# A convolution in blocks of sixteen features, and a second layer spread over the end of the first

## The chip, the cores and the metric

The kernel runs on one core of a Trainium2 chip. The metric is the device time of one execution in microseconds (us), lower is better. The engines are TensorE (PE, matmuls; PEld are its weight loads), VectorE (DVE), ScalarE (ACT), GpSimd (POOL) and SyncE (SP, which issues the transfers).

## The reference

Two layers are applied to x of 64 batches x 32 channels x 512 features (2048 rows of 512). Each has a conditional part that works on the channels of a batch, and a feed-forward part that works on the features of a row, and the result of each pair is added to its residual.

```python
# layer 0, conditional: a mixture of eight 32x32 matrices per batch
att = softmax(gelu(gelu(emb @ W0 + b0) @ W1 + b1) @ W2 + b2)
mixed = einsum('boi,bih->boh', einsum('bk,koi->boi', att, w8), x) + (att @ bias_k)[:, :, None]
# layer 0, feed-forward, with dequantized 4-bit weights (512 -> 1792 -> 512)
x1 = x + dot(silu(dot(mixed, gate)) * dot(mixed, up), down)
# layer 1, conditional: a convolution of nine taps along the 512 features, four channel groups of eight
conv = conv1d(x1, weight, padding=4, groups=4) + einsum('nd,od->no', cond, c_weight)[:, :, None] + fside[None, :, None]
# layer 1, feed-forward: a dense 512x512 layer with a low-rank part per eight batches, and a shared one
out = x1 + conv @ kernel + bias + lora_B @ (lora_A @ conv) + shared_B @ (shared_A @ conv)
```

Products that need float32 accuracy are made of three matmuls of a faster type (`F32R`), from a high part (a rounded copy) and a low part (what is left): high x high, high x low and low x high. So every tile that feeds a product gets a "hi" copy, mostly by ACT, and a "lo" subtraction, by DVE or POOL.

## The kernel before, in words

The 2048 rows are four token blocks (`TB`) of 512 tokens (16 batches each). A step `u` is one of 56 units (`UNITS`): token block u // 14 and one of 14 slices of 128 hidden features. In a step PE makes four groups of gate and four of up (`project`, two matmuls each) and four tiles of `down` (`down`, two matmuls each) of the unit three steps earlier (`LAG`). ACT takes group 0 (`first_group`), silu, the high part of the product and two of the down tiles (`scale_down`); DVE adds groups 1 to 3 of gate and up (`add_group`) and two of the down tiles (`add_down`), eight additions in a step; POOL multiplies, makes the low part of the product and adds the two down tiles that ACT scaled. In the last token block the second layer begins: a list of offsets (`TURN_AT`, `CONV_AT`, `CTX_AT`, `BACK_AT`, `AX_AT`, `LIN_AT` ...) says at which step each piece stands, and the steps run on past 56 without gate and up. Every engine walks the same steps, and within a step its own written order is its queue.

PSUM is a ring of eight banks in the order of `ring_order`: a tile takes the bank of the tile eight places before, once an engine has freed it (`claim`, `freed`).

The second layer goes through 16 groups `q`. Before, a group is four batches: the residual of 128 features-by-phase rows is turned in blocks of 32x32 (`turn`, DVE, L959), so that rows hold (phase of the feature, channel) and the columns of a batch hold the features a phase apart; ACT makes the high part (`turned_hi`, L648) and POOL the low one (`turned_lo`, L840) in a tile with a column of padding on each side; the convolution is nine matmuls (`convolve`, L459: three shifts of a column x three products of parts); ACT adds the context per batch (`add_ctx`, L669, four pieces); DVE turns the result back (`turn_back`, L968); ACT and DVE make the parts of the input of the dense layer (`back_in_hi` L658, `back_in_lo` L973). After four groups a token block is complete: twelve matmuls give the low-rank product "ax" (`lora_down`, L496), whose parts ACT and DVE make (L690 to L692, L1003), and four output tiles "lin" of 12 + 3 matmuls follow (`linear`, L508 and L516), each finished by DVE (`finish`, L1014) and stored. `gate_a` (L472) and `gate_b` (L481) select the low-rank matrices of the batches. `select_gates` (L943, L948) and the splits of `kernel` (L698, L845) are further preparation.

The stretch before step 0 (attention, zero points, first mixing) takes about 18 us; a few matmuls without use (`keep_busy`, L396) fill PE's waits there.

Of the kernel before, what the change touches and what calls it, by code (L numbers as in the profile page):

```python
# [8 lines left out]
ALU = mybir.AluOpType  # L9
# [30 lines left out]
LORA_A_AT, LORA_B_AT = UNITS - 8, UNITS  # L40
KERNEL_AT = (UNITS - 8, UNITS - 7, UNITS + 1, UNITS + 2)
TURN_AT = UNITS - 5
SPLIT_AT = TURN_AT + 1
CONV_AT = TURN_AT + 2
CTX_AT = TURN_AT + 3
BACK_AT = TURN_AT + 4
SHARED_AT = UNITS + 2
AX_AT = UNITS + 3
LIN_AT = UNITS + 4
# [4 lines left out]
START = dict(w0=128, emb=B, b0=1, w1=128, b1=1, w2=KX, b2=KX, cw=128, fside=1, sel=128, own=B // 4, one=B)  # L54
CONV_W = 3 * P
# [14 lines left out]

def second_layer(v):

    out = []
    if 0 <= v - LORA_A_AT < PH:
        out.append((("lora_a", v - LORA_A_AT), "dve2"))
    if v == LORA_B_AT:
        out.append((("lora_b", 1), "dve2"))
    if 0 <= v - LIN_AT < TB * C:
        out.append((("lin", *divmod(v - LIN_AT, C)), "dve2"))
    if v >= AX_AT and (v - AX_AT) % C == 0 and (v - AX_AT) // C < TB:  # L80
        out.append((("ax", (v - AX_AT) // C), "dve2"))
    if 0 <= v - CONV_AT < NQ:
        out.append((("conv", v - CONV_AT), "act2"))
    return out


def ring_order():
# [18 lines left out]
    add("dve", "ctx")  # L106
    codes(1)
    add("att", "att")
    codes(3 * AHEAD)
    for c in range(G):  # L110
        add("dve", "mix", 0, c)
    for u in range(STEPS):
        tb, it = divmod(u, IT)
        if u == LORA_B_AT:
            add("dve2", "lora_b", 0)
# [17 lines left out]
def ffn_block_kernel(nc, start, keep, conv, codes, zeros, x_rows, x_phase, k_raw, lora_a, lora_b, shared, out):  # L133
    ring = ring_order()
    place = {tile: n for n, (tile, _) in enumerate(ring)}
    turns = {"act": 0, "dve": 0, "act2": 0, "dve2": 0, "att": 0}
# [5 lines left out]
    with ExitStack() as ctx:  # L142
# [20 lines left out]
        convw = sb("convw", [P, 2, 3 * P], F32R)  # L163
# [5 lines left out]
        ctxb = sb("ctxb", [P, B])  # L169
# [19 lines left out]
        conv_f = load[:, 512:512 + CONV_W]  # L189
# [23 lines left out]
        def k_f(k):  # L213
            return load[:, (0, 1536, 1024, 2048)[k]:(0, 1536, 1024, 2048)[k] + 512]
        la_f = load[:, 2048:4096].rearrange("p (k n) -> p k n", k=4)
        lb_f = la_f
        shb_f = load[64:96, 3072:3584]
# [3 lines left out]
        ar = wgu[:, 0:3072].rearrange("p (h k t r) -> p h k t r", h=2, k=PH, t=TB)  # L221
        cin = wgu[:, 7168:9248].rearrange("p (s h b m) -> p s h b m", s=2, h=2, b=QB)
        kr = wgu[:, 3072:7168].rearrange("p (h k c m) -> p h k c m", h=2, k=PH, c=C)
        br = wd[0:96, 2048:6144].rearrange("p (t h c m) -> p h t c m", h=2, t=TB, c=C)
        turned = load[:, 4096:4608]
        couts = (load[:, 512:1024], load[:, 4608:5120])
        backs = (load[:, 1536:2048], load[:, 0:512])
# [12 lines left out]
        staged = part  # L240
# [6 lines left out]
        k_in, la_in, lb_in, shared_in = sem("k_in"), sem("la_in"), sem("lb_in"), sem("shared_in")  # L247
        k_rest_in = [sem(f"k_in{k}") for k in range(1, PH)]
        stored = [sem(f"stored{i}") for i in range(3)]
        filled = sem("filled")  # L250
        freed = {name: sem(f"freed_{name}") for name in ("act", "dve", "act2", "dve2", "att")}
# [17 lines left out]
        pads = sem("pads")  # L269
        ax_pads = sem("ax_pads")  # L270
# [4 lines left out]
        sh_hi, sh_lo, sh_b_lo = sem("sh_hi"), sem("sh_lo"), sem("sh_b_lo")  # L275
# [48 lines left out]
        def _(sp):  # L324
# [39 lines left out]
            sp.wait_ge(conv_lo, 1)  # L364
            sp.dma_start(k_f(0), k_raw[:, 0:512]).then_inc(k_in, 16)
            for k in range(1, PH - 1):
                sp.dma_start(k_f(k), k_raw[:, 512 * k:512 * (k + 1)]).then_inc(k_rest_in[k - 1], 16)
            sp.wait_ge(agg_ready, TB)
            sp.dma_start(sha_f.rearrange("p k r -> p (k r)"), shared[:, H:]).then_inc(shared_in, 16)
            is_filled(sp, "lora_a", PH - 1)  # L370
            sp.dma_start(lb_f, lora_b).then_inc(lb_in, 16)
            is_filled(sp, "lora_b", 1)
            sp.dma_start(shb_f, shared[64:96, 0:H]).then_inc(shared_in, 16)
            sp.dma_start(k_f(PH - 1), k_raw[:, 512 * (PH - 1):512 * PH]).then_inc(k_rest_in[PH - 2], 16)
# [9 lines left out]
        def _(pe):  # L384
# [65 lines left out]

            def convolve(q):
                t = claim("conv", q)
                if q == 0:
                    pe.wait_ge(conv_lo, 1)
                pe.wait_ge(turn_lo, q + 1)
                n = 0
                for j in range(3):
                    for w, x in ((0, 0), (0, 1), (1, 0)):
                        last = pe.matmul(t, convw[:, w, j * P:(j + 1) * P], cin[:, q % 2, x, :, j:j + P],  # L459
                                         start=(n == 0), stop=(n == 8))  # L460
                        n += 1
                last.then_inc(filled, 1)
# [12 lines left out]
            def gate_b(half):  # L475

                t = claim("lora_b", half)
                if half == 0:
                    pe.wait_ge(lb_in, 16)
                for n in range(4):  # L480
                    last = pe.matmul(t, gsel(n)[:, half * P:(half + 1) * P], lb_f[:, n, :],  # L481
                                     start=(n == 0), stop=(n == 3))
                last.then_inc(filled, 1)

            THREE = ((0, 0), (0, 1), (1, 0))
# [15 lines left out]
            def linear(tb, c):  # L501
# [9 lines left out]
                if c == 0:  # L511
                    is_freed(pe, "ax", tb)
                    is_freed(pe, "lora_b", tb // 2)
# [8 lines left out]
            for (kind, *at), _ in ring:  # L522
# [16 lines left out]
                elif kind == "ctx":  # L539
                    pe.matmul(claim("ctx")[:, 0:B], first("cw"), first("emb"),  # L540
# [661 lines left out]
```

## Time and profile before

| | us |
|---|---|
| median of 3 runs (lowest, highest) | 472.36 (472.18, 473.74) |
| the profiled execution, whole | 473.16 |
| its span in the profile | 471.4 |
| PE busy | 463.3 (2051 matmuls) |
| DVE busy | 393.2 |
| POOL busy | 341.1 |
| ACT busy | 284.4 |

The span is what the trace of the execution covers; the whole time has 1.76 us around it. Busy time is a union of the instructions' durations, and matmuls overlap in it, so a PE that is busy all the time is not proof that it runs at its best: the distance between the starts of neighbouring groups says how fast it goes.

### The profile page before, as it was taken

Reading aid. Unit: us, or ns where it says so; the run is one execution under the profiler, and the core shown is the slowest. Engines: PE = TensorE matmul, PEld = TensorE weight load, DVE = VectorE, ACT = ScalarE, POOL = GpSimd, SP = SyncE. Lnnn points to the kernel's source line nnn. Section 1 sums busy time; section 2 is a strip of 40 time slices with the busy share of each in tenths; the row PEclk is TensorE's granted clock in tenths of the full one; section 3 lists DMA queues with packets and bytes.
Section 4 is the critical chain, followed back from the end, with each engine's and each line's share of the span. In section 5 each row is a group of like instructions: output and inputs, shape, how many; then the busy total and the mean of one; then the engine's idle time right before and its main releaser. Section 6 shows DMA issues by size and latency. Waiting matters only on the chain.

```text
span 471.4 us, 6778 instructions
## 1 busy us (share of the span) xinstructions
PE 463.3 (98%) x2051; PEld 373.3 (79%) x2051; DVE 393.2 (83%) x598; ACT 284.4 (60%) x529; POOL 341.1 (72%) x276
## 2 busy tenths in 40 slices
PE   8999999999999999999999999999999989999997
PEld 6877788878887888888788888888786668787875
DVE  3899999899999889999998999999986886454431
ACT  5567776767667766666766666675685763433210
POOL 2559999869999978999988899999896982121000
PEclk9999999999999999999999999999999989999999
DMA  8574535150000002000000300000100001111112
GB/s 316 183 249 142 202 108 186 83 196 1 1 1 1 2 0 91 0 2 0 0 2 23 141 0 1 1 1 12 79 2 0 28 2 45 46 45 45 46 46 88
DMA packets 11316, 28.45 MB, mean 60 GB/s; under 512 B 1264, under 2 KB 1776, under 8 KB 10000
## 3 DMA queue, kind: packets, MB, share of 16 engines
q1 hardware_dynamic: 11136, 27.76, 16.7%
q8 instruction: 16, 0.26, 0.2%
q10 hardware_dynamic: 144, 0.26, 0.1%
q14 instruction: 20, 0.16, 0.1%
HBM read 23.82 MB, written 4.19 MB: 59 GB/s over the span
## 4 chain that ended last, share of the span: by engine, by line
PE 88%; issue 4%; POOL 3%; DVE 2%; ACT 2%; ACTq 0%; POOLq 0%; DVEq 0%
PE psum L435 38%; PE psum L447 19%; PE psum L508 9%; PE psum L459 6%; PE psum L420 3%; PE psum L496 3%; PE psum L516 2%; PE psum L408 2%; POOL acc L817 2%; PE psum L481 1%; PE psum L396 1%; PE psum L405 1%; PE psum L424 1%; PE psum L472 1%; POOL hid L823 1%
## 5 line engine op out<-in xcount | busy, mean ns | idle before, releaser
L435 PE MATMUL psum<-mixed,wgu 128*128 128x512 f32 x896 | 245.3, 392 | 0.2
L925 DVE SCALAR_TENSOR_TENSOR acc<-psum,kc,acc 128x512 f32<-128x512 f32 x336 | 234.4, 742 | 6.7 <-ACT acc L604 3.5
L435 PEld LDWEIGHTS psum<-mixed,wgu 128*128 128x128 f32 x896 | 167.0, 188 | 37.9 <-ACT part L616 1.2
L835 POOL TENSOR_TENSOR resid<-resid,part 128x512 f32<-128x512 f32 x112 | 145.8, 1302 | 4.2 <-ACT part L616 3.4
L447 PE MATMUL psum<-hid,wd 128*128 128x512 f32 x448 | 137.4, 391 | 0.0
L604 ACT ACTIVATE acc<-psum,kc 128x512 f32<-128x512 f32 x112 | 76.3, 684 | 67.9 <-PE psum L435 54.3
L447 PEld LDWEIGHTS psum<-hid,wd 128*128 128x128 f32 x448 | 84.0, 188 | 18.7 <-issue 0.5
L817 POOL TENSOR_TENSOR acc<-acc 128x512 f32<-128x512 f32 x56 | 74.2, 1325 | 32.8 <-ACT acc L596 30.8
L936 DVE SCALAR_TENSOR_TENSOR resid<-psum,kc,resid 128x512 f32<-128x512 f32 x112 | 82.6, 740 | 3.0 <-PE psum L447 3.0
L616 ACT ACTIVATE part<-psum,kc 128x512 f32<-128x512 f32 x112 | 76.0, 681 | 2.8 <-PE psum L447 2.8
L823 POOL TENSOR_TENSOR hid<-acc,hid 128x512 fp32r<-128x512 f32 x56 | 73.0, 1303 | 1.5 <-ACT hid L609 1.5
L840 POOL TENSOR_TENSOR wgu<-load,wgu 128x512 fp32r<-128x512 f32 x16 | 20.7, 1293 | 42.4 <-ACT wgu L648 42.4
L609 ACT ACTIVATE hid<-acc 128x512 fp32r<-128x512 f32 x56 | 35.4, 633 | 22.3 <-POOL acc L817 22.2
L508 PE MATMUL psum<-mixed,wgu 128*128 128x512 f32 x192 | 46.4, 390 | 0.0
L508 PEld LDWEIGHTS psum<-mixed,wgu 128*128 128x128 f32 x192 | 36.0, 188 | 8.0
L596 ACT ACTIVATE acc<-acc 128x512 f32<-128x512 f32 x56 | 35.0, 625 | 4.4 <-DVE acc L925 4.2
L459 PE MATMUL psum<-wgu,convw 128*128 128x512 f32 x144 | 37.0, 401 | 0.2 <-POOL wgu L840 0.2
L669 ACT ACTIVATE load<-psum,ctxb 128x128 f32<-128x128 f32 x64 | 18.2, 368 | 31.3 <-PE psum L459 31.3
L459 PEld LDWEIGHTS psum<-wgu,convw 128*128 128x128 f32 x144 | 27.1, 189 | 7.6 <-issue 1.1
L973 DVE TENSOR_TENSOR mixed<-load,mixed 128x512 fp32r<-128x512 f32 x16 | 15.1, 943 | 21.4 <-ACT mixed L658 21.4
L1014 DVE SCALAR_TENSOR_TENSOR part<-psum,kc,resid 128x512 f32<-128x512 f32 x16 | 11.8, 737 | 14.8 <-PE psum L516 14.7
L420 PEld LDWEIGHTS psum<-blocks,load 128*128 128x128 f32 x128 | 16.8, 191 | 1.1
(105 smaller groups left out, 326.7 us busy)
## 6 DMA issues: line engine op xcount, KB each, us to landing
load<-codes SPq DMA_DIRECT2D x22, 256.0 KB, 3.0
resid<-codes SPq DMA_DIRECT2D x20, 256.0 KB, 3.6
load<-x_rows SPq DMA_DIRECT2D x4, 1024.0 KB, 6.2
resid<-x_phase SPq DMA_DIRECT2D x4, 1024.0 KB, 6.3
out<-part SPq DMA_DIRECT2D x16, 256.0 KB, 2.0
load<-lora_a SPq DMA_DIRECT2D x1, 1024.0 KB, 4.7
load<-k_raw SPq DMA_DIRECT2D x4, 256.0 KB, 5.8
load<-lora_b SPq DMA_DIRECT2D x1, 1024.0 KB, 4.7
```

Of the source, the lines that this page charges most:

```text
L435: last = pe.matmul(t, wgu_v[:, it, kind, g, :], mixed_v[:, tb % 2, half, g, :], start=(half == 0), stop=(half == 1))
L447: last = pe.matmul(t, wd_v[:, it, c, :], hid[:, u % HBUF, half, :], start=(half == 0), stop=(half == 1))
L459: last = pe.matmul(t, convw[:, w, j * P:(j + 1) * P], cin[:, q % 2, x, :, j:j + P], start=(n == 0), stop=(n == 8))
L508: pe.matmul(t, kr[:, w, k, c, :], lin_in[:, tb % 2, x, k, :, :].rearrange("p b o -> p (b o)"), start=(n == 0), stop=False)
L604: act.activation(acc[:, u % 2, kind, :], bank(name, u, 0), ACT.Copy, scale=sgu[:, u % IT, kind, 0:1]).then_inc(freed["act"], 1)
L609: act.activation(hid[:, u % HBUF, 0, :], acc[:, u % 2, 1, :], ACT.Copy).then_inc(hid_hi, 1)
L616: act.activation(part[:, n % 3, :], bank("down", u, c), ACT.Copy, scale=sd[:, c, u % IT:u % IT + 1]).then_inc(freed["act"], 1)
L817: pool.tensor_tensor(acc[:, u % 2, 1, :], acc[:, u % 2, 0, :], acc[:, u % 2, 1, :], ALU.mult).then_inc(prod_done, 1)
L823: pool.tensor_tensor(hid[:, u % HBUF, 1, :], acc[:, u % 2, 1, :], hid[:, u % HBUF, 0, :], ALU.subtract).then_inc(hid_lo, 1)
L835: pool.tensor_tensor(r, r, part[:, n % 3, :].rearrange("p (b o) -> p b o", b=BB), ALU.add).then_inc(added, 1)
L925: dve.scalar_tensor_tensor(a, bank(name, u, g), sgu[:, u % IT, kind, g:g + 1], a, ALU.mult, ALU.add).then_inc(freed["dve"], 1)
L936: dve.scalar_tensor_tensor(r, bank("down", u, c).rearrange("p (b o) -> p b o", b=BB), sd[:, c, it:it + 1], r, ALU.mult, ALU.add).then_inc( ...
```

## The change

The convolution is cut another way. Rows of a turned tile are now sixteen neighbouring features x eight channels, one channel group of a whole token block (a group `q` is token block q // 4, channel group q % 4), and the 512 columns are 16 batches x 32 blocks of sixteen features. Nine taps reach four features into the blocks on either side. So one 128x128 matrix (three products of parts: three matmuls) covers the taps inside a block, and a second tile, `around`, holds in its four times 32 rows the four features before and the four after, high and low parts (two matmuls). Five matmuls a group instead of nine. ACT fills `around` by four more copies of 32 partitions, two from the turned tile and two from the low part that POOL wrote. The feature order of weights, residual and output is changed on the host to fit.

The second layer is spread: block 0 is turned at steps 44, 46, 48, 50 instead of 51 to 54, the others from 53 on; ax and lin begin three steps earlier (56 and 57). The lora_b product is in quarters, the kernel is loaded into its own space and split at steps 50 to 54. `add_ctx` goes from ACT to DVE as one addition of a broadcast context; the low part of the way back is DVE's for q < 4 and POOL's from q = 4 on, behind `turned_lo` in POOL's step; `backs` are two buffers there. Tiles of the ring that `conv`, `ax` and `lin` use have counters of their own.

```diff
-LORA_A_AT, LORA_B_AT = UNITS - 8, UNITS
-TURN_AT = UNITS - 5
-SPLIT_AT = TURN_AT + 1
-CONV_AT = TURN_AT + 2
-CTX_AT = TURN_AT + 3
-BACK_AT = TURN_AT + 4
-AX_AT = UNITS + 3
-LIN_AT = UNITS + 4
+LORA_A_AT, LORA_B_AT = UNITS - 11, (UNITS - 6, UNITS - 4, UNITS - 3, UNITS - 2)
+KERNEL_LO_AT = (UNITS - 6, UNITS - 4, UNITS - 3, UNITS - 2)
+SHARED_AT = (UNITS - 2, UNITS + 2, UNITS + 6, UNITS + 10)
+FIRST_TURN = UNITS - 12
+AX_AT = UNITS
+LIN_AT = UNITS + 1
+def turn_step(q):
+    return FIRST_TURN + 2 * q if q < NG else UNITS - 7 + q
+def back_step(q):
+    return turn_step(q) + (5 if q < NG else 4)
 def second_layer(v):
+    for q in at(v, lambda q: turn_step(q) + 3):
+        out.append((("conv", q), "conv"))
...
             def convolve(q):
-                pe.wait_ge(turn_lo, q + 1)
-                for j in range(3):
-                    for w, x in ((0, 0), (0, 1), (1, 0)):
-                        last = pe.matmul(t, convw[:, w, j * P:(j + 1) * P], cin[:, q % 2, x, :, j:j + P], ...)
+                pe.wait_ge(turn_lo, q + 1)
+                for n, (w, x) in enumerate(THREE):
+                    pe.matmul(t, convw[:, w, g * P:(g + 1) * P], main_rows(q, x), start=(n == 0), stop=False)
+                pe.wait_ge(around_hi, q + 1)
+                pe.wait_ge(around_lo, q + 1)
+                for w in range(2):
+                    last = pe.matmul(t, convw[:, w, (NG + g) * P:(NG + g + 1) * P], around(q),
+                                     start=False, stop=(w == 1))
...
             def turned_hi(q):
+                act.activation(main_rows(q, 0), turned[q % 2], ACT.Copy).then_inc(turn_hi, 1)
+                act.activation(places(around(q, slice(0, 32)))[:, :, 0:S - 1], places(turned[q % 2][0:32, :])[:, :, 1:S], ACT.Copy)
+                act.activation(places(around(q, slice(96, 128)))[:, :, 1:S], places(turned[q % 2][96:128, :])[:, :, 0:S - 1],
+                               ACT.Copy).then_inc(around_hi, 1)
+            def around_low(q):
+                act.wait_ge(turn_lo, q + 1)
+                act.activation(places(around(q, slice(32, 64)))[:, :, 0:S - 1], places(main_rows(q, 1)[0:32, :])[:, :, 1:S], ACT.Copy)
+                act.activation(places(around(q, slice(64, 96)))[:, :, 1:S], places(main_rows(q, 1)[96:128, :])[:, :, 0:S - 1],
+                               ACT.Copy).then_inc(around_lo, 1)
...
 @@ block.scalar, second_layer_last(v) @@
+                for q in at(v, lambda q: turn_step(q) + 2):
+                    around_low(q)
+                for q in at(v, back_step):
+                    if q >= NG:
+                        back_in_hi(q)
+                for q in at(v, lambda q: turn_step(q) + 1):
+                    turned_hi(q)
...
 @@ block.gpsimd, after add_down(u - LAG, 1) in a step @@
+                for q in at(u, lambda q: turn_step(q) + 1):
+                    turned_lo(q)
+                for q in at(u, back_step):
+                    if q >= NG:
+                        back_in_lo(q)
...
 @@ block.vector, second_layer_first(v) @@
+                for q in at(v, lambda q: turn_step(q) + 4):
+                    add_ctx(q)
+                    turn_back(q)
 ...
@@ block.vector, second_layer_last(v) @@
+                for q in at(v, back_step):
+                    if q < NG:
+                        back_in_lo(q)
+                for q in at(v, turn_step):
+                    turn(q)
                 if at_step(v, LIN_AT, TB * C):
                     finish(*divmod(v - LIN_AT, C))
...
+            def add_ctx(q):
+                is_filled(dve, "conv", q)
+                if q:
+                    dve.wait_ge(back_done, q)
+                dve.tensor_tensor(places(couts), places(bank("conv", q)),
+                                  ctxb[:, g, tb * BB:(tb + 1) * BB].unsqueeze(2).to_broadcast([P, BB, S]),
+                                  ALU.add).then_inc(freed["conv"], 1)
...
                 if (it, kind) == (1, 2):
-                    keep_busy(t, 5)
+                    keep_busy(t, 2)
```

## Rows read from the trace of the kernel before

**Rows 1.** The page's first part: busy time, share and instructions of an engine.
```profile
PE 463.3 (98%) x2051; PEld 373.3 (79%) x2051; DVE 393.2 (83%) x598; ACT 284.4 (60%) x529; POOL 341.1 (72%) x276
```
**Rows 2.** Windows of 20 us: busy per engine (instructions), granted clock, DMA share, GB/s.
```profile
280.00:300.00 20.00, 20.00 (x90) 16.57 (x89) 19.89 (x32) 12.85 (x22) 18.48 (x15) 1.00 0.00 1
...
380.00:400.00 20.00, 20.00 (x84) 15.87 (x83) 15.02 (x21) 8.93 (x23) 9.47 (x7) 0.95 0.07 27
...
420.00:440.00 20.00, 20.00 (x88) 15.90 (x88) 8.98 (x15) 7.47 (x20) 2.39 (x2) 1.00 0.11 41
```
**Rows 3.** Timeline of steady steps: start us, us, engine, line, merged count.
```profile
282.14 0.75 DVE L936 SCALAR_TENSOR_TENSOR resid<-psum,kc,resid 128x512 f32<-128x512 f32 x1
...
286.35 1.07 PE L435 MATMUL psum<-mixed,wgu 128*128 128x512 f32 x4
...
287.58 0.74 DVE L936 SCALAR_TENSOR_TENSOR resid<-psum,kc,resid 128x512 f32<-128x512 f32 x1
...
196.76 2.71 DVE L925 SCALAR_TENSOR_TENSOR acc<-psum,kc,acc 128x512 f32<-128x512 f32 x4
...
202.03 2.71 DVE L925 SCALAR_TENSOR_TENSOR acc<-psum,kc,acc 128x512 f32<-128x512 f32 x4
```
**Rows 4.** Timeline around select_gates, DVE and PE.
```profile
299.12 0.21 DVE L943 TENSOR_TENSOR kc<-kc 128x64 f32<-128x64 f32 x1
...
300.46 2.72 DVE L925 SCALAR_TENSOR_TENSOR acc<-psum,kc,acc 128x512 f32<-128x512 f32 x4
...
305.41 1.18 PE L435 MATMUL psum<-mixed,wgu 128*128 128x512 f32 x4
```
**Rows 5.** The chain that ended last, second layer: start us, us, what.
```profile
357.11 3.43 PE psum L481 x8
...
388.72 2.13 PE psum L459 x9
390.86 2.76 PE psum L508 x12
394.31 2.11 PE psum L459 x9
```
**Rows 6.** Timeline of PE before and after ax(0), and its last group.
```profile
373.96 2.36 PE L459 MATMUL psum<-wgu,convw 128*128 128x512 f32 x9 [0.21 <-POOL wgu L840]
378.66 4.52 PE L496 MATMUL psum<-mixed,wgu 128*96 128x512 f32 x12 [2.34 <-issue]
383.03 2.27 PE L459 MATMUL psum<-wgu,convw 128*128 128x512 f32 x9
...
467.27 0.86 PE L516 MATMUL psum<-hid,wd 96*128 96x512 f32 x3
```
**Rows 7.** Timeline of the start: the matmuls without use before the first mixing.
```profile
11.94 1.97 PE L396 MATMUL psum<-onesr 128*128 128x512 f32 x5
```
**Rows 8.** Groups by line and shape: count | busy us, mean ns | idle before.
```profile
L959 DVE STREAM_TRANSPOSE load<-resid 128x512 f32<-128x512 f32 x16 | 11.1, 695 | 5.2 <-POOL wgu L840 5.2
L917 DVE TENSOR_TENSOR mixed<-psum,mixed 128x512 fp32r<-128x512 f32 x16 | 11.0, 690 | 6.7 <-ACT mixed L591 6.7
...
L472 PE MATMUL psum<-kc,load 128*128 128x64 f32 x32 | 4.0, 268 | 0.0
...
L692 ACT ACTIVATE hid<-psum 32x512 fp32r<-32x512 f32 x4 | 2.4, 589 | 0.0
...
L979 DVE TENSOR_TENSOR wgu<-psum,wgu 128x256 fp32r<-128x256 f32 x4 | 1.6, 412 | 0.0
```
**Rows 9.** Timeline of parts on the way back: beside POOL's work, and alone.
```profile
381.42 1.66 DVE L973 TENSOR_TENSOR mixed<-load,mixed 128x512 fp32r<-128x512 f32 x1
...
406.07 0.62 ACT L648 ACTIVATE wgu<-load 128x512 fp32r<-128x512 f32 x1
406.20 0.69 DVE L973 TENSOR_TENSOR mixed<-load,mixed 128x512 fp32r<-128x512 f32 x1 [4.82 <-ACT mixed L658]
406.77 1.20 POOL L840 TENSOR_TENSOR wgu<-load,wgu 128x512 fp32r<-128x512 f32 x1 [6.87 <-ACT wgu L648]
```

More of the change, by code:

```diff
@@ L449, in down, with context @@
                 last.then_inc(filled, 1)
+            THREE = ((0, 0), (0, 1), (1, 0))
             def convolve(q):
                 t = claim("conv", q)
+                g = q % NG
                 if q == 0:
-                    pe.wait_ge(conv_lo, 1)
+                    pe.wait_ge(conv_lo, 4)
                 pe.wait_ge(turn_lo, q + 1)
-                n = 0
-                for j in range(3):
-                    for w, x in ((0, 0), (0, 1), (1, 0)):
-                        last = pe.matmul(t, convw[:, w, j * P:(j + 1) * P], cin[:, q % 2, x, :, j:j + P],
-                                         start=(n == 0), stop=(n == 8))
-                        n += 1
+                for n, (w, x) in enumerate(THREE):
[5 more added lines that the diff above has]
+                                     start=False, stop=(w == 1))
+                last.then_inc(filled, 1)
+            def context():
+                t = claim("ctx")
+                pe.wait_ge(cw_ready, 1)
+                for g in range(NG):
+                    last = pe.matmul(t[:, g * B:(g + 1) * B],
+                                     part[:, 0, g * P:(g + 1) * P], first("emb"), start=True, stop=True)
                 last.then_inc(filled, 1)
@@ L539, in _ @@
                 elif kind == "ctx":
-                    pe.matmul(claim("ctx")[:, 0:B], first("cw"), first("emb"),
-                              start=True, stop=True).then_inc(filled, 1)
+                    context()
                 elif kind == "att":
@@ L677, in lora_a_hi, with lora_b_hi @@
                                ACT.Copy).then_inc(la_hi, 1)
-            def lora_b_hi(half):
-                is_filled(act, "lora_b", half)
+            def lora_b_hi(quarter):
+                is_filled(act, "lora_b", quarter)
+                half, cols = divmod(quarter, 2)
                 for h in range(2):
-                    last = act.activation(br[0:64, 0, 2 * half + h, :, :].rearrange("p c m -> p (c m)"),
-                                          bank("lora_b", half)[64 * h:64 * h + 64, :], ACT.Copy)
+                    last = act.activation(br[0:64, 0, 2 * half + h, 2 * cols:2 * cols + 2, :].rearrange("p c m -> p (c m)"),
+                                          bank("lora_b", quarter)[64 * h:64 * h + 64, 0:H // 2], ACT.Copy)
                 last.then_inc(lb_hi, 1)
@@ L871, in _ @@
                     pool.wait_ge(ab_lo, tb + 2)
+                if u in (UNITS, UNITS + 1):
+                    pool.wait_ge(added, (u - LAG) * POOLED)
+                    pool.wait_ge(turn_lo, len([q for q in range(NQ) if turn_step(q) + 1 < u]))
+                    lora_pads(u - UNITS)
                 if 1 <= u <= UNITS:
@@ L1047, in _ @@
             dve.tensor_copy(identr[:, :], ident).then_inc(zeros_ready, 1)
-            for (kind, *at), _ in ring[:place["gate", 0, 0]]:
-                if kind == "zero" and at[1] < 2 and at != [0, 0]:
-                    split_codes(*at)
+            for (kind, *of), _ in ring[:place["gate", 0, 0]]:
+                if kind == "zero" and of[1] < 2 and of != [0, 0]:
+                    split_codes(*of)
+                elif kind == "ctx":
+                    is_filled(dve, "ctx")
+                    dve.tensor_tensor(ctxb[:, :, :], bank("ctx")[:, 0:NG * B].rearrange("p (g b) -> p g b", g=NG),
+                                      first("fside").unsqueeze(2).to_broadcast([P, NG, B]), ALU.add)\
+                       .then_inc(freed["ctx"], 1)
                 elif kind == "logit":
```

341 lines of the change are left out of this document (169 added, 172 removed).

## The prediction

> **What bounds the kernel now.** I read the page's busy shares first, then the windows by stage, then the timelines of single stretches. The shares name TensorE (PE), busy 98% of the span [rows 1], but a share is a mean over unlike stages. The windows separate them [rows 2]. From 280 to 300 us (steady steps of the first layer) PE and DVE are full and POOL has 18.5 of 20 us. From 420 to 440 us (the second layer) PE is still full while DVE does 9.0 and POOL 2.4. So there are two regimes: up to step 55 three engines are nearly level, and after it PE alone is the bound.
>
> The steady regime in numbers: one step is 287.58 - 282.14 = 5.44 us from one addition of the last down product to the next [rows 3], which is 24 matmuls of 0.227. DVE, when it is behind, does its eight additions in 202.03 - 196.76 = 5.27 us [rows 3]. So DVE has 0.17 us of slack in a step: whatever is added to DVE there, and not to PE, soon counts. POOL's four operations (an L817, an L823 and two L835) are of the same order. How far DVE may fall behind is seen at select_gates: it holds DVE from 299.12 to 300.46 (1.34 us), and PE hardly notices (its next slow group is 1.18 where 1.07 is normal) [rows 4]. I take 1.2 us as what PE tolerates.
>
> The second layer in numbers, from the chain that ended last [rows 5]: a convolution of nine matmuls 2.13, the twelve of a linear 2.76, and one step 394.31 - 388.72 = 5.59, which leaves 0.70 for the linear's last three. The twelve of lora_down ("ax") are as many as a linear's first, 2.76. One place is not full: the convolution at 373.96 is followed by ax(0) only at 378.66, 4.70 later instead of 2.13, and the twelve of ax(0) then take 383.03 - 378.66 = 4.37 instead of 2.76 [rows 5, 6]. That is 2.57 us of waiting (ax(0) waits for the fourth low part, DVE's L973) and 1.6 us of slow matmuls after it; the granted clock of 380 to 400 us is 0.95 [rows 2], so part of it ran at 1.2 GHz instead of 2.4. Last, PE ends at 467.27 + 0.86 = 468.13, and a finish and a store follow to 471.4 [rows 6]; the change leaves these.
>
> **The change part by part.**
>
> *Matmuls removed.* Sixteen convolutions go from nine to five: 64 matmuls at 2.13 / 9 = 0.237 are 15.1 us, all on PE, which bounds the stage where most of them lie. The lora_b product is cut in four instead of two with the same columns, so nothing. At the start, three idle-filling matmuls go (1.97 / 5 = 0.39 each, 1.2 us [rows 7]) and a context product of four times 64 columns comes before the first mixing (priced by lora_a's L472, also four of 64 columns: 4.0 us over four tiles, so 1.0 [rows 8]). Both lie where PE waits for DVE's blocks anyway, so I take 0, with bounds of -1.2 and +1.0. A POOL copy at the start (L840 has the size: 1.2 to 1.3) lies in POOL's idle time before attention.
>
> *Work moved into the steady steps.* The four groups of token block 0 now turn at steps 44, 46, 48, 50, are added and turned back at 48, 50, 52, 54, and get their low part on DVE at 49, 51, 53, 55; turns of block 1 follow at 53 to 55, lora_a at 46 to 49, lora_b quarters at 51, 53, 54, 55. Prices for DVE [rows 8]: a turn or a turn back 0.70 (L959; 0.66 behind other work), lora_a's low part 0.41 (L979; 0.33 behind other work, with the same discount), a lora_b quarter twice that (0.66), add_ctx like L917 (from PSUM and SBUF, 0.69; 0.65). The low part is less certain: L973 takes 0.69 at 406.20, where POOL stands still, and 1.66 at 381.42, beside POOL's work [rows 9]. POOL is busy in steps 49 to 55, so I take 1.4 and keep 0.69 and 1.66 as ends. PE gets a convolution (5 x 0.237 = 1.18) at 47, 49, 51, 53, lora_a (1.0) at 45 to 48 [rows 8] and a lora_b quarter (two halves of 3.43 [rows 5], so 1.72) at 50, 52, 53, 54.
> The Trainium skill (SBUF — State Buffer, "SBUF: two separate sides") says that VectorE instructions with two SBUF inputs and GpSimd ones take one shared port pair in turn, the loser blocked for a whole instruction; the trace agrees (1.66 against 0.69). With a whole block the estimate is 0.69 + 1.20 = 1.9 for each low part, and the sum below would be 2 us worse.
> DVE's load less PE's, step by step: 43 +1.2 (select_gates now stands here), 44 +0.8 (turn and memsets), 45 -1.2, 46 -0.2, 47 -2.0, 48 +1.2, 49 +0.4, 50 +0.1, 51 +0.7, 52 -0.5, 53 -0.35, 54 +1.0, 55 +0.5 before its low part. Running these up from 0, not below -1.0 and with 1.2 tolerated, PE loses 0.75 at 44, 0.2 at 51, 0.15 at 54 and 0.5 at 55: 1.6 us. Bounds: 0 (the cheap low part and more tolerance) and 4 (the dear one, less tolerance). ACT's extra copies there (0.59 for 32 partitions [rows 8], 0.62 for 128 [rows 9]) stay within ACT's idle time (12.85 of 20 us busy [rows 2]), except at 54 and 55, where they delay silu but not yet a product that PE waits for. The weights of the convolution are now split in four pieces at steps 28 to 31, each about 0.2 over DVE's slack: 0.8 in all, under the tolerance, so 0 (up to 1.5 if POOL collides).
>
> *The wait before ax(0).* It stands at step 56 now. The old wait and slow matmuls go: -2.57 - 1.6 = -4.2. What is late next is the same thing, the fourth low part: in the steady steps DVE ends a step 2.0 us after PE begins the next (287.58 + 0.74 = 288.32 against 286.35 [rows 3]), here it is up to 1.5 later, and the low part ends at about +4.8, while PE, after eight matmuls of down (1.85, at 0.23 each) and a convolution (1.18), asks for it at +3.0. So 1.9 us come back. Nearest to it is the wait of 2.57 that was followed by the slow twelve, so I add 1.6: 3.5 us. Bounds 0 and 4.2.
>
> *ax(1) and ax(2).* In the tail a step is 1.18 + 2.76 + 0.70 = 4.64 instead of 5.59. DVE's queue ties the way back to PE: add_ctx(q) stands behind the finish of the step before, which waits for PE's linear. From the end of that linear: finish 0.75 (like the additions of rows 3), add_ctx 0.69, turn back 0.70, high part on ACT 0.64, and then POOL, whose queue has turned_lo ahead of the new back_in_lo; turned_lo waits for turned_hi, which ACT does after the high part. So instead of one low part (1.20 [rows 9]) a turned_hi (0.63), a turned_lo (1.20) and the low part (1.20) follow, with hand-overs of about 0.08 (ACT ends at 406.07 + 0.62 = 406.69, POOL starts at 406.77 [rows 9]): the low part is there at about 6.05. PE has a convolution and a linear in between, 4.64. Each of these two waits is new: 1.45, together 2.9. Had DVE kept the low part, 0.69 would follow at once and hide. For ax(3) no turned_lo is queued, so the low part comes at 4.35, but PE has one linear alone (3.45): 0.9. I take no fall of the clock for these three: the rows have a gap of 0.21 before the convolution at 373.96, which then ran at its usual pace, and the one of 2.57, which did not [rows 6]; 1.45 lies about midway, and the forecast leaves the fall to rival B. With a fall each is 1.6 more.
>
> *Sum.* Against the profiled time of 473.16 (span 471.4 and 1.76 around it): -15.1 - 4.2 + 1.6 + 3.5 + 2.9 + 0.9 = -10.4, so 462.8. The median of the three runs is 472.36, 0.8 lower: 462.0.
>
> **The rivals.**
> *A: the waits hide.* If DVE is not behind at step 55 and the chain is shorter than I add it up, 3.5 + 2.9 + 0.9 fall away: 454.7. For it: the tail leaves ACT, DVE and POOL mostly idle. Against it: the order of POOL's queue is written down.
> *B: the clock falls at every ax.* Three times 1.6 is 4.8: 466.8 with the clock alone, and with the upper bound of 4 for the steady steps 462.0 + 4.8 + 2.4 = 469.2. For it: the slow twelve of ax(0) before. Against it: the waits are shorter.
> The Trainium skill (TensorE: Matmul & The Clock Gate, Part 1) says that the array falls to half its clock once it has been idle and gets it back after sustained work; the trace agrees at ax(0) alone, and by that rule three shorter waits need not cost a fall.
> *C, the other side: ScalarE becomes the bound of the tail.* Each group now needs four ACT copies of 32 partitions and 496 elements, besides two of 0.64. At 0.59 each [rows 8] ACT has 3.64 in a step of 4.64, and about 0.34 more for its share of ax. The rows have no copy that moves data between partitions with gaps. From about 0.75 each ACT passes PE (4 x 0.75 + 1.62 = 4.64); at 0.95 it adds 0.8 in each of some 13 steps, and the 10.4 are gone; at 1.1 it adds 1.4, which makes 462.0 + 18 = 480. Then the five matmuls do not shorten the steps, and the change does not do what it says.
>
> **How the numbers follow.** A measurement of this kernel tells about 0.3% (1.4 us) from no change. Forecast (457.5 to 465.5) 0.55; A (under 457.5) 0.17; B (465.5 to 470.9) 0.16; C 0.12, of which 0.05 falls within 0.3% and 0.07 above. So faster 0.88, same 0.05, slower 0.07. The range leaves out some 0.15 above and 0.05 below: 454.5 to 468.5, which holds the ends of the unknown prices (4 against 1.6, 0 against 3.5) singly.
>
> **What would show it.** Five PE records in a convolution of about 1.18; steps of 4.64 in the tail; waits before ax of 1.9, 1.45, 1.45 and 0.9 with POOL's back_in_lo as the last releaser for the last three; DVE without idle time from step 43 to 55, and PE losing about 1.6 there. The prediction is wrong if the steps of the tail are longer than 5 us (C), if PE runs through ax(1) and ax(2) (A), or if the windows there grant under 0.95 (B).

## The result and the profile after

The changed kernel takes 467.84 us (median of 4 runs, 467.48 to 468.13); the kernel before takes 473.0 beside it. The ratio is 0.9891, 95% interval [0.9869, 0.9913]: 5.2 us saved where 462.0 us (10.4 saved) was forecast. The profiled execution is one of 467.48 with a span of 465.7. First the busy shares of the page (they answer [rows 1]) and three windows of 20 us (busy per engine, granted clock, DMA share, GB/s; they answer [rows 2]).

```profile
PE 450.4 (97%) x2006; PEld 361.5 (78%) x2006; DVE 396.8 (85%) x614; ACT 308.0 (66%) x539; POOL 356.2 (76%) x289
```
```profile
280.00:300.00 20.00, 19.74 (x89) 15.23 (x88) 19.78 (x36) 14.49 (x26) 19.51 (x15) 1.00 0.00 1
...
340.00:360.00 20.00, 18.12 (x79) 14.17 (x77) 18.20 (x28) 14.40 (x27) 15.42 (x13) 1.00 0.01 2
...
420.00:440.00 20.00, 18.52 (x82) 14.67 (x81) 9.29 (x15) 10.24 (x18) 7.09 (x6) 1.00 0.13 50
```

The window of 340 to 360 is the one to look at: PE, DVE and POOL all work less than in 280 to 300, in steps that got more work. When three engines all idle at once, they may be waiting for each other. To see where the time went, the span is cut at three marks that every trace has, the silu of a step on ACT. These are the marks of the changed kernel (start us, us, engine, line):

```profile
196.46 0.62 ACT L646 ACTIVATE acc<-acc 128x512 f32<-128x512 f32 x1
...
284.25 0.62 ACT L646 ACTIVATE acc<-acc 128x512 f32<-128x512 f32 x1
...
373.48 0.63 ACT L646 ACTIVATE acc<-acc 128x512 f32<-128x512 f32 x1
```

They belong to steps 28, 43 and 55. The third column is what the prediction's own prices make of a stretch: nothing new before step 43; 12 x 5.44 + 4 x 1.18 + 4 x 1.0 + 4 x 1.72 + 1.6 = 82.5 from 43 to 55; the rest of its 461.0 after that. The last column is the best kernel of the experiments below.

| stretch, us | before | forecast | after | all orders changed |
|---|---|---|---|---|
| start to silu(28) | 195.60 | 195.6 | 196.46 | 195.90 |
| silu(28) to silu(43) | 86.54 | 86.5 | 87.79 | 88.51 |
| silu(43) to silu(55) | 73.40 | 82.5 | 89.23 | 83.46 |
| silu(55) to the end | 115.86 | 96.4 | 92.22 | 89.53 |
| span | 471.4 | 461.0 | 465.7 | 457.4 |

The miss of 4.7 us is +0.9, +1.3, +6.7 and -4.2. So the loss is mostly in steps 44 to 55, and the tail came out better than forecast. The +0.9 is not shown to be the change's: up to step 28 the code is the same in the experiments below but for the one with five idle-filling matmuls, and silu(28) stands between 195.57 and 196.82 there. The tail first, in PE's timeline (it answers [rows 5]):

```profile
390.78 0.85 PE L499 MATMUL psum<-wgu,convw 128*128 128x512 f32 x3
391.46 0.62 PE L503 MATMUL psum<-wgu,convw 128*128 128x512 f32 x2
391.92 2.88 PE L559 MATMUL psum<-mixed,wgu 128*128 128x512 f32 x12
394.64 0.86 PE L567 MATMUL psum<-hid,wd 96*128 96x512 f32 x3
395.33 0.85 PE L499 MATMUL psum<-wgu,convw 128*128 128x512 f32 x3
```

A convolution is 391.92 - 390.78 = 1.14, and a step 395.33 - 390.78 = 4.55 (forecast 1.18 and 4.64). The four products ax, each with the wait ahead of it in brackets (they answer [rows 6]):

```profile
374.35 2.98 PE L547 MATMUL psum<-mixed,wgu 128*96 128x512 f32 x12 [0.50 <-issue]
...
401.53 2.99 PE L547 MATMUL psum<-mixed,wgu 128*96 128x512 f32 x12 [1.48 <-POOL mixed L903]
...
424.22 2.99 PE L547 MATMUL psum<-mixed,wgu 128*96 128x512 f32 x12 [1.49 <-DVE load L1037]
...
445.17 2.99 PE L547 MATMUL psum<-mixed,wgu 128*96 128x512 f32 x12 [0.87 <-POOL mixed L903]
```

From where PE would have begun without a wait (the length of the group ahead, start to start, taken from an undisturbed step) the gaps are 0.65, 1.65, 1.65 and 1.04. The third bracket names DVE's add_ctx (L1037), which ended at 424.13, but by the code ax(2) needs the low part that POOL's back_in_lo (L903) finished 0.05 us earlier (422.83 + 1.25 = 424.08), and a bank; which of the two ended the wait, the run that moves back_in_lo alone decides below. None of the four waits was followed by slow matmuls: the twelve take 2.98 to 2.99 each time, and the granted clock is 1.00 in every window after 20 us, the upper of the two levels (2.4 GHz).

Now steps 44 to 55. The table of waits of 280 to 380 us has, among others, these two lines (us in total, times, longest):

```profile
DVE acc L993 <- PE psum L473: 4.6, 7, 1.9
PEld psum L473 <- DVE load L1037: 4.1, 4, 1.8
```

DVE waits for PE and PE for DVE. One such place, the timeline around the first convolution:

```profile
308.62 0.61 PE L503 MATMUL psum<-wgu,convw 128*128 128x512 f32 x2
...
309.36 0.75 DVE L1004 SCALAR_TENSOR_TENSOR resid<-psum,kc,resid 128x512 f32<-128x512 f32 x1
...
312.01 0.75 DVE L993 SCALAR_TENSOR_TENSOR acc<-psum,kc,acc 128x512 f32<-128x512 f32 x1 [1.91 <-PE psum L473]
...
312.68 0.68 DVE L1037 TENSOR_TENSOR load<-psum,ctxb 128x512 f32<-128x512 f32 x1
...
313.42 0.73 PE L473 MATMUL psum<-mixed,wgu 128*128 128x512 f32 x2 [0.53 <-DVE load L1037]
```

The convolution's tile is complete at 308.62 + 0.61 = 309.23, and DVE is free at 310.1. But the next entry of DVE's queue is the addition of gate group 1 of the new step (L993), which PE delivers only at 312.0. So add_ctx (L1037), which would free the convolution's bank, starts at 312.68, 2.6 us after it could. PE meanwhile walks on through the ring of eight banks, comes to the tile that needs this bank, and stands. It happens again with lora_a's tiles (L1058: four waits of weight loads, 1.9 us) and with three of the four quarters of lora_b (L1067: 2.0 us).

The Trainium skill (PSUM — Partial Sum Buffer, "Engine vs sequencer instructions") says that the queues of VectorE, ScalarE and GpSimd are strictly first in, first out. The trace agrees: add_ctx had all it needed for 2.6 us and did not pass the addition ahead of it.

### The profile page after: what moved, and what is told of

It reads as the page before. It is cut to its first block and busy times, and to the rows that moved or that the text cites. A ratio compares the mean times of both kernels' runs of the same rounds, so it can differ in the third digit from the quotient of the medians.

```text
span 465.7 us, 6764 instructions
## 1 busy us (share of the span) xinstructions
PE 450.4 (97%) x2006; PEld 361.5 (78%) x2006; DVE 396.8 (85%) x614; ACT 308.0 (66%) x539; POOL 356.2 (76%) x289
## 5 line engine op out<-in xcount | busy, mean ns | idle before, releaser
L473 PE MATMUL psum<-mixed,wgu 128*128 128x512 f32 x896 | 249.0, 394 | 3.8 <-DVE load L1037 2.3
L993 DVE SCALAR_TENSOR_TENSOR acc<-psum,kc,acc 128x512 f32<-128x512 f32 x336 | 234.6, 742 | 6.7 <-PE psum L473 5.3
L559 PE MATMUL psum<-mixed,wgu 128*128 128x512 f32 x192 | 46.1, 389 | 0.0
L897 POOL TENSOR_TENSOR wgu<-load,wgu 128x512 fp32r<-128x512 f32 x16 | 20.7, 1294 | 22.5 <-ACT wgu L697 22.5
L1094 DVE SCALAR_TENSOR_TENSOR acc<-psum,kc,resid 128x512 f32<-128x512 f32 x16 | 12.0, 748 | 26.5 <-PE psum L567 26.5
L903 POOL TENSOR_TENSOR mixed<-load,mixed 128x512 fp32r<-128x512 f32 x12 | 15.3, 1273 | 7.6 <-ACT mixed L717 7.6
L1083 DVE TENSOR_TENSOR hid<-psum,hid 32x256 fp32r<-32x256 f32 (+1 forms) x12 | 6.1, 506 | 14.6 <-ACT hid L741 14.5
L446 PE MATMUL psum<-wgu,identr 128*128 128x512 f32 x42 | 17.6, 429 | 0.0
L985 DVE TENSOR_TENSOR mixed<-psum,mixed 128x512 fp32r<-128x512 f32 x16 | 11.1, 691 | 7.7 <-ACT mixed L641 7.7
```

Source lines behind the costliest of these rows:

```text
L473: last = pe.matmul(t, wgu_v[:, it, kind, g, :], mixed_v[:, tb % 2, half, g, :], start=(half == 0), stop=(half == 1))
L559: pe.matmul(t, kr[:, w, k, c, :], lin_in[:, tb % 2, x, k, :, :].rearrange("p b o -> p (b o)"), start=(n == 0), stop=False)
L993: dve.scalar_tensor_tensor(a, bank(name, u, g), sgu[:, u % IT, kind, g:g + 1], a, ALU.mult, ALU.add).then_inc(freed["dve"], 1)
```

## The experiments

Each run stands beside runs of the kernel before on its own chip (medians 472.91 to 473.48).

| what differs from the changed kernel | median us | ratio to before, 95% interval |
|---|---|---|
| nothing | 467.84 | 0.9891 [0.9869, 0.9913] |
| context first on DVE | 464.38 | 0.9821 [0.9806, 0.9835] |
| context, lora_a, lora_b first | 460.76 | 0.9745 [0.9729, 0.9762] |
| POOL: way back first | 465.51 | 0.9851 [0.9826, 0.9877] |
| five idle-filling matmuls again | 468.01 | 0.9903 [0.9884, 0.9923] |
| splits of the weights later | 470.70 | 0.9948 [0.9935, 0.9960] |
| POOL makes all low parts | 467.61 | 0.9886 [0.9870, 0.9901] |
| nine matmuls again | 477.91 | 1.0108 [1.0094, 1.0122] |
| DVE's, POOL's order and later splits | 463.77 | 0.9809 [0.9796, 0.9823] |
| all orders | 459.36 | 0.9709 [0.9695, 0.9722] |
| all orders, select_gates in three | 460.95 | 0.9742 [0.9728, 0.9755] |
| all orders, nine matmuls | 471.29 | 0.9960 [0.9948, 0.9973] |

**Order or load in steps 44 to 55.** Two theories: DVE simply has too much to do there (load, L), or what frees a bank stands behind what waits for PE (order, W). The first run moves one instruction of DVE's step and takes no work away.

```diff
+                for q in at(u, lambda q: turn_step(q) + 4):
+                    add_ctx(q)
                 if u < UNITS:
                     add_group(u, 0, 1)
```

> The changed kernel took 467.8 us. Only the place of add_ctx in DVE's step is changed: ahead of the first addition (group 1 of gate) instead of behind it. Theory W (order): in steps 44 to 55 PE waits for a bank that the convolution holds, and DVE frees it late because add_ctx stands behind an addition that itself waits for PE; the trace of the changed kernel has 4.1 us of waits of weight loads for add_ctx there. W expects these waits gone and 463.5 to 465. Theory L (load): DVE simply has too much work in these steps, whatever its order; L expects 467.3 to 468.3, with the same waits under another name.

Measured: 464.38, 3.5 us less, and silu(43) to silu(55) takes 86.33 instead of 89.23. No wait for L1037 is left in the table of this run; those for lora_a's and lora_b's parts (L1058, L1067) are still there. The second run moves the parts of lora_a and lora_b ahead too, on DVE and on ACT.

```diff
+                if u - 1 in LORA_B_AT:
+                    lora_b_lo(LORA_B_AT.index(u - 1))
+                if at_step(u, LORA_A_AT + 1, PH):
+                    lora_a_lo(u - LORA_A_AT - 1)
                 if u < UNITS:
                     add_group(u, 0, 1)
...
+                if u - 1 in LORA_B_AT:
+                    lora_b_hi(LORA_B_AT.index(u - 1))
                 if u < UNITS:
                     first_group(u, 0)
```

> As the kernel before this one in the list, and the low parts of lora_a and of the lora_b quarters stand ahead of the first addition too (on ACT the high part of a lora_b quarter stands ahead of first_group). The trace of the changed kernel has 1.9 and 2.0 us of waits of weight loads for those two. W expects 460 to 463; L expects 467 to 468.5.

Measured: 460.76, and the stretch takes 83.40: 5.8 us less than in the changed kernel, with the same instructions. In its table of waits the two lines have shrunk from 4.6 and 4.1 us to these:

```profile
DVE acc L993 <- PE psum L473: 0.6, 1, 0.6
PEld psum L473 <- DVE load L1037: 0.3, 1, 0.3
```

The counterpart takes work from DVE and leaves the order: POOL makes the first four low parts of the way back too.

```diff
                 for q in at(u, back_step):
-                    if q >= NG:
-                        back_in_lo(q)
+                    back_in_lo(q)
```

> POOL makes the low part of the way back for all sixteen groups, so DVE loses four operations of 1.16 to 1.32 us at steps 49, 51, 53 and 55. Load theory (DVE is overfull in steps 44 to 55, and that is why PE lost some 8 us there): 3 us or more are gained, 462 to 465. Order theory (the additions that free a bank stand behind additions that wait for PE; how much DVE has to do matters little): within 1.5 us of the changed kernel, 466.5 to 469.5, and ax(0) later, since POOL is as full there as DVE.

Measured: 467.61, within 0.3 us of the changed kernel, though DVE lost four operations of 1.26 us on average (L1052). The stretch takes 89.09, and ax(0) comes later, as the order theory has it (a gap of 1.32 instead of 0.65). Order explains 5.8 us of the stretch; less work for DVE, given to POOL, is worth nothing while the order stands. By itself this run does not rule out a limit by load, since it fills POOL; that the same instructions in another order take 5.8 us less does.

**The waits before ax(1) to ax(3).** The prediction put them down to POOL's queue (theory P), where the low part of the way back stands behind turned_lo.

```diff
                 for q in at(u, back_step):
                     if q >= NG:
                         back_in_lo(q)
                 for q in at(u, lambda q: turn_step(q) + 1):
                     turned_lo(q)
```

> Only POOL's order in a step is changed: back_in_lo ahead of turned_lo. Before ax(1) and ax(2) PE waited 1.65 us each, before ax(3) 1.04. Theory P (POOL's queue): back_in_lo waits behind turned_lo, which waits for ACT; P expects the first two waits to shrink to under 0.5 and ax(3) to keep its own, so 465.3 to 466.0. Rival: the way back is long by itself (finish, add_ctx, turn, high part), and the order of the last piece matters little; the waits stay above 1.2 each and the time at 467.2 to 468.2.

Measured: 465.51, 2.3 less. The trace places 1.4 of it: the gap before ax(2) fell from 1.65 to 0.40, so it was POOL's low part that ended it, and the one before ax(1) fell only to 1.5. The timeline of this run ahead of ax(1) says why:

```profile
397.73 0.62 ACT L705 ACTIVATE wgu<-wgu 32x496 fp32r<-32x496 f32 x1 [0.99 <-POOL wgu L897]
...
399.00 0.63 ACT L717 ACTIVATE mixed<-load 128x512 fp32r<-128x512 f32 x1
...
399.71 1.26 POOL L903 TENSOR_TENSOR mixed<-load,mixed 128x512 fp32r<-128x512 f32 x1 [2.02 <-ACT mixed L717]
...
401.12 2.99 PE L547 MATMUL psum<-mixed,wgu 128*96 128x512 f32 x12 [1.33 <-POOL mixed L903]
```

POOL is ready and waits 2.02 for ACT, whose high part (L717) stands behind the copies into `around` (L705), which wait for POOL's turned_lo (L897). The same pattern again, one engine further: moved in one queue, the wait turned up in the next. So the run with all orders takes the changed orders of DVE, ACT and POOL together and puts ACT's high part ahead of these copies as well.

```diff
                 for q in at(v, back_step):
                     if q >= NG:
                         back_in_hi(q)
                 for q in at(v, lambda q: turn_step(q) + 2):
                     around_low(q)
```

> The two orders together, and one more: DVE and ACT take the context's, lora_a's and lora_b's parts ahead of their additions of gate and up (460.8 alone), POOL takes the low part of the way back ahead of the low part of the turned tile, and ACT the high part of the way back ahead of the copies that wait for that tile. With POOL's order alone PE still waited 1.33 us before ax(1), because ACT's high part then stood behind copies that waited 0.99 us for POOL. Theory P (these waits are queue order on POOL and ACT and nothing else): no wait over 0.3 us before ax(1) and ax(2), 0.9 before ax(3) stays (nothing was queued ahead there), 460.8 less about 2.6 to 3.0, 457.8 to 458.2. Rival (the chain from the linear's end is too long by itself): 0.9 or more stays before ax(1), 459 to 460.

Measured: 459.36, 0.9709 of the kernel before, the best of all. The waits before ax(1) and ax(2) are gone but for this (and the same 0.17 at 415.92; by the measure of gaps used above, 0.34 each); the one before ax(3) stays at 0.87:

```profile
394.60 2.94 PE L547 MATMUL psum<-mixed,wgu 128*96 128x512 f32 x12 [0.17 <-POOL mixed L903]
```

From silu(55) to the end it takes 89.53, 2.6 less than the run with DVE's orders alone (459.5 - 367.40 = 92.1), as theory P has it. By medians the difference is only 1.4 (that run's profiled execution was the longest of its four), so the expected 457.8 to 458.2 was missed by 1.2, and the time lies in the rival's band of 459 to 460. The waits, by which the two theories differ, went as P has it. Part of the difference lies elsewhere: silu(28) to silu(43), where these two kernels do the same, took 88.51 here and 87.81 there (see the splits below).

**The matmuls themselves.** Nine again in each convolution. The two matmuls on the neighbouring features are issued three times, so their part is added three times over and the output is not that of the reference; the length of a convolution on PE is what this tries.

```diff
-                for w in range(2):
+                for n in range(6):
+                    w = n % 2
```

> The two matmuls on the neighbouring features are issued three times, so that a convolution has nine matmuls again and adds its outer part three times over; everything else is the changed kernel. Theory (PE is the bound wherever the convolutions stand, and the four matmuls taken away were worth their own length): 64 times 0.23 to 0.237 are 14.7 to 15.2 us more, a part of which falls into waits that PE has anyway (before ax(1) to ax(3), 4.3 us in the changed kernel, and in steps 47 to 53): 478 to 482.5. Rival (the convolution was hidden behind other waits, and the gain of the changed kernel comes from elsewhere): under 474.

> The run with all the orders (459.4), with the two matmuls on the neighbouring features issued three times, so that a convolution has nine matmuls again and adds its outer part three times over. In the changed kernel itself the same edit cost 10.1 us where 64 matmuls of 0.23 are 14.7: the waits before ax(1) and ax(2) shrank from 1.65 to about 0.75 each, and others may have. Theory (a matmul is worth its whole length once the waits that hid it are gone): 13.5 to 15 us more, 472.9 to 474.4. Rival (a third of what was removed never lay on the path, whatever the queues' order): about 10 us more, 469.5.

Measured: 10.1 us more in the changed kernel and 11.9 with all orders; both below the first theory's band, the second time between the two theories. So the four matmuls lie on the path for the most part, but not wholly. Where PE is full, a convolution counts whole: in the second run the tail's steps are 394.95 - 389.49 = 5.46, 0.91 more for four matmuls, 0.2275 each:

```profile
389.49 0.85 PE L499 MATMUL psum<-wgu,convw 128*128 128x512 f32 x3
...
394.95 0.85 PE L499 MATMUL psum<-wgu,convw 128*128 128x512 f32 x3
```

Of the 64 x 0.2275 = 14.6, some 4.5 (2.7 with all orders) disappear into waits: with nine matmuls the waits before ax(1) and ax(2) of the changed kernel are 0.59 each instead of 1.48 and 1.49, because the longer convolution covers them, and the waits before ax(0) (0.65) and before the first linear's last three (0.73) are gone.

**The splits of the convolution's weights.** DVE's four operations (L1200) stand at steps 28 to 31. The first and the last two of them in the changed kernel:

```profile
197.16 0.42 DVE L1200 TENSOR_TENSOR convw<-load,convw 128x256 fp32r<-128x256 f32 x1
...
208.37 1.44 DVE L1200 TENSOR_TENSOR convw<-load,convw 128x256 fp32r<-128x256 f32 x1
...
215.00 1.14 DVE L1200 TENSOR_TENSOR convw<-load,convw 128x256 fp32r<-128x256 f32 x1
```

```diff
-CONVW_AT = 2 * IT
+CONVW_AT = 2 * IT + MIX_AT
```

> The four splits of the convolution's weights move from steps 28 to 31 to the mixing steps of the third token block (four steps from 35 on). In the changed kernel the last two of them took 1.44 and 1.14 us beside POOL's work (0.42 each for the first two), and steps 30 to 32 were 5.59, 6.27 and 6.33 long instead of about 5.44. Theory S (the splits overload DVE there and PE pays): about 1.2 us less, 466.4 to 467.0, and steps 30 to 32 back at 5.4 to 5.6. Rival (the long steps come from something else there, or the new place is as full): the same time within 0.5 us, and the long steps stay or turn up at 35 to 38.

Measured: 470.70, 2.9 more: the expectation was wrong in sign, yet its first half held. From silu(28) to silu(33) the changed kernel takes 29.00, this run 27.75 and the kernel before 27.77; so the splits cost 1.25 there. This price is not fixed: in the other traces with the same code up to there, silu(28) to silu(33) takes 28.5 where none of the four splits is long (0.42 to 0.43 each) and 29.74 where three are (1.44, 1.14, 1.13), so 0.75 to 2.0 us. In the new place they took 1.36, 1.14, 1.12 and 1.13, and silu(33) to silu(43) became 0.9 longer. The rest came in step 44, 9.46 instead of 6.43, at an operation that the edit doesn't touch: select_gates. The timeline of this run there (DVE and, last, PE):

```profile
284.30 1.11 DVE L1011 TENSOR_TENSOR kc<-kc 128x64 f32<-128x64 f32 x1
285.33 1.79 DVE L1016 TENSOR_TENSOR agg<-kc 128x512 f32<-128x512 f32 x1
287.05 1.75 DVE L1016 TENSOR_TENSOR blocks<-kc 128x512 f32<-128x512 f32 x1
...
289.52 0.73 PE L485 MATMUL psum<-hid,wd 128*128 128x512 f32 x2 [2.27 <-DVE acc L993]
```

And that of the changed kernel, DVE and POOL:

```profile
284.91 0.22 DVE L1011 TENSOR_TENSOR kc<-kc 128x64 f32<-128x64 f32 x1
284.95 2.53 POOL L874 TENSOR_TENSOR acc<-acc 128x512 f32<-128x512 f32 x1 [0.38 <-ACT acc L646]
285.04 0.69 DVE L1016 TENSOR_TENSOR agg<-kc 128x512 f32<-128x512 f32 x1
285.64 0.69 DVE L1016 TENSOR_TENSOR blocks<-kc 128x512 f32<-128x512 f32 x1
```

In the changed kernel DVE began 0.04 us before POOL and POOL paid (2.53 instead of 1.30); with the later splits POOL's product had begun at 284.04, 0.26 before DVE, and DVE paid three times (288.72 - 284.30 = 4.42 instead of 1.34). The Trainium skill (SBUF — State Buffer, "SBUF: two separate sides") says that of a VectorE operation with two SBUF inputs and a GpSimd one that reads SBUF, whichever starts first holds the shared ports for its whole instruction. These rows agree on who waits, in both directions; but POOL's delay of 1.23 us is about the length of DVE's three operations together (1.34), not of the first alone (0.22).

The expectation for DVE's and POOL's orders with the later splits was set down before this was known:

> Together: DVE and ACT take the context, lora_a's and lora_b's parts ahead of their additions of gate and up, POOL takes the low part of the way back ahead of the low part of the turned tile, and the splits of the convolution's weights move to the mixing steps. If the three causes add up: 460.8 less 2.3 (POOL's order) less 1.2 (the splits) is 457.2. If they only take each other's place: near 460.8.

Measured: 463.77, not 457.2. Its step 44 is 9.45 long as well: the later splits lose in it again. That select_gates is better spread was tried on top of all orders, one operation in each of steps 41 to 43.

```diff
-                if u == LORA_A_AT - 2:
-                    select_gates()
+                if at_step(u, LORA_A_AT - 4, 3):
+                    select_gates(u - LORA_A_AT + 4)
```

> As the run with all the orders, and select_gates, three DVE operations in a row at step 43 before, is cut to one operation in each of the steps 41, 42 and 43. In the changed kernel the three took 1.34 us and POOL's product beside them 2.53 instead of 1.30; in the run with the moved splits the three took 4.42 us and PE lost 3 us more. Theory G (what they cost, 1.0 us in step 44, is their running side by side with POOL): the steps 42 to 44 sum to 0.5 to 1.0 us less, 457.0 to 457.6. Rival (each meets POOL for itself and DVE has 0.17 us of slack in a step, so that three meetings cost more than one): 0.5 to 2 us more, 458.5 to 460.

Measured: 460.95, 1.6 more. The three took 1.21, 1.40 and 1.41, and the steps ending at silu(42) to silu(44) 6.06, 6.60 and 6.59 instead of 5.44, 5.44 and 6.42. Three meetings with POOL are dearer than one that DVE wins.

**The idle-filling matmuls.** Five again (`keep_busy(t, 5)`), to see whether their removal lowered the clock at the start and cost time (theory K).

> The three matmuls without use at the start are put back (5 instead of 2), all else as in the changed kernel, whose first unit comes 0.87 us later than in the kernel before and whose PE has a granted clock of 0.83 in the first 20 us instead of 1.00. Theory K: without these matmuls the clock falls, and the matmuls ahead of the first mixing run at 1.2 GHz; K expects a clock near 1.00 there and 466.6 to 467.2. Rival C: the context product, which now stands in this stretch, costs the time, and the clock only follows; C expects the first unit as late as before or later, and 467.8 to 468.6.

Measured: 468.01, no difference that these intervals tell from the changed kernel. Theory K fails: with five matmuls the granted clock of the two windows of 10 us at the start is 0.97 and 0.69, as low in the mean as with two (0.92 and 0.74). The late start of the changed kernel's profiled execution (0.9 us at silu(28)) is not theirs either: here silu(28) is at 197.54, later still. Rival C is not borne out by it: the run with the context first does the same context product at the start, and its silu(28) is at 195.57, as in the kernel before.

## Why the prediction missed

The sign and the range (454.5 to 468.5) held; the size did not: 5.2 us of the 10.4 came, and the error would have been larger had the tail not been overpriced. By its own steps:

- **"Work moved into the steady steps", 1.6 us: the step that failed.** By the prediction's prices the stretch is 82.5, measured 89.2, which makes this term 8.3 instead of 1.6. With the orders changed and the same work it is 83.5, 1.0 from the sum; so the sum was about right for the load as a whole (its single prices were not taken apart) and 5.8 us were of a kind that it did not have: PE and DVE waiting for each other over a bank. It ran DVE's surplus up step by step as if DVE could always work on what is there. That add_group stands ahead of the second layer in DVE's step could be read in the code; that a bank of PE's is held behind it was not asked. The run that took load away (no gain) and the two that took order away (3.5 and 7.1 us by medians) tell the two apart.
- **Splits of the convolution's weights, taken as 0 "up to 1.5 if POOL collides".** They collide: 1.44 and 1.14 instead of 0.42, and 1.25 us of time. Even in traces where none collides 0.75 is lost, near the 0.8 that the prediction took to be tolerated, and where three collide it is 2.0, over the bound. This is the +1.3 of the second stretch.
- **ax(0), 3.5.** It was 0.65 in the changed kernel and 0.99 with all orders, with no slow matmuls. The wait was overestimated, and the fall of the clock seen before [rows 6] (granted 0.63 from 378.6 to 383.1 us there) did not come back after waits of up to 1.65.
- **ax(1) to ax(3), 1.45, 1.45 and 0.9.** Measured 1.65, 1.65 and 1.04. The order of POOL's queue was one cause, as the prediction had it: moved, the wait before ax(2) fell to 0.40. It did not suffice for ax(1), where a second queue, ACT's, stood behind it, of which the prediction did not speak.
- **Matmuls removed, 15.1.** One is 0.2275 instead of 0.237, so 14.6, and a step of the tail 4.55 instead of 4.64. Put back, they cost 10.1 and 11.9, since part of them fills waits.
- **The low part on DVE, 1.4 between 0.69 and 1.66.** It took 1.16 to 1.32, between the ends of [rows 9] and less than the 1.9 of the estimate with a whole block. **Start, 0.** No difference with five matmuls; the context product was not tried by itself.
- **Rivals.** A (454.7, the waits hide) did not come. B: no window grants less than 1.00 at any ax. C: ACT's copies of 32 partitions (L698 to L706) take 0.60 to 0.62, under the 0.75 from which it would decide. None of the three was the mechanism that moved the result; a rival by which a bank is held up in a queue was missing.

In the tail the errors offset one another: 2.85 from ax(0), 1.1 from 12 steps of 0.09, less 0.55 for the other ax, is 3.4 of the 4.2 us by which it beat the forecast. Against it stands a wait that the sum did not have, 0.73 before the first linear's last three (383.60 on PE, for DVE's low part of ax, L1083). So some 1.5 us were not traced. That the forecast missed by no more than it did is in this part luck: the tail's 4.2 covered most of the 6.7 lost in steps 44 to 55.

## What to carry to other kernels

When a consumer of PSUM is moved to another engine or another step, ask not only how long it takes but what stands ahead of it in that queue, and whether that entry waits for the engine which needs the bank: what frees a bank for PE goes ahead of what waits for PE. Where DVE and PE each show a wait for the other, in the same windows and with neither full, suspect order before load; here one moved line told them apart. After a wait has been removed, look at the next queue in the chain before counting the gain.

## What the runs showed that was not expected

- The price of an operation of DVE beside POOL depends on which began first, and an edit some steps earlier (the splits) can turn it round: select_gates took 1.34 us or 4.42 us, and its step 6.43 or 9.46. It differs even without an edit: the splits at steps 28 to 31, with the same code ahead of them, cost 0.75, 1.25 or 2.0 us in different executions.
- The granted clock of the first 20 us differs between executions of nearly the same start: 0.92 and 0.74 (the two windows of 10 us) in the changed kernel's, 1.00 and 1.00 in the one with the context, lora_a and lora_b first. The time as a whole hardly shows it: the four runs with the context first took 464.43 and 464.02 us at a mean clock of 1.00, and 464.52 and 464.33 at 0.993.
